# A four-layer ViT tower rewritten by halves of the tokens, in tiles of 128 consecutive tokens

**Trace summary.** One profiled execution on the slowest core, in us unless ns is written; L12 is line 12 of the kernel. 1 busy time (PEld: TensorE's weight loads), 2 busy tenths in 40 slices (PEclk: granted clock), 3 DMA queues, 4 the chain that ended last, 5 costly groups with the idle time before them and its releaser, 6 DMA issues. The chain is left out here.

```text
span 386.4 us, 4753 instructions; the slowest of 8 cores (383.9 to 386.8 us)
## 1 busy us (share of the span) xinstructions
PE 319.5 (83%) x1722; PEld 206.8 (54%) x1722; DVE 189.2 (49%) x611; ACT 119.6 (31%) x207; POOL 60.2 (16%) x64
## 2 busy tenths in 40 slices
PE   3969968997878764889986899889997998688990
PEld 3634968886435543433262679623245787576530
DVE  0166179904554537401454454441246997450665
ACT  1013226640604010575302444286422300305000
POOL 9132023543004114000011000200004002020000
PEclk9995979996998965999999999899999999858796
DMA  7993000000000000000000000000000000000001
GB/s 155 324 313 140 2 0 1 2 2 1 0 1 2 2 0 1 0 0 2 0 3 0 0 2 1 2 0 0 2 0 0 3 0 0 2 0 0 0 1 27
DMA packets 4870, 9.53 MB, mean 25 GB/s; under 512 B 1008, under 2 KB 3824, under 8 KB 4592
## 3 DMA queue, kind: packets, MB, share of 16 engines
q1 hardware_dynamic: 3488, 8.13, 6.8%
q10 hardware_dynamic: 1360, 1.11, 1.4%
HBM read 8.98 MB, written 0.26 MB: 24 GB/s over the span
## 5 line engine op out<-in xcount | busy, mean ns | idle before, releaser
L168 PE MATMUL banks<-zeros 128*128 128x256 f32 x292 | 80.9, 438 | 16.3 <-PEq L177 15.8
L168 PEld LDWEIGHTS banks<-zeros 128*128 128x128 f32 x292 | 62.9, 221 | 30.2 <-issue 18.9
L154 POOL TENSOR_TENSOR rs<-ve,halves 128x4 f32<-128x4 f32 x22 | 24.1, 1097 | 216.4 <-DVE ve L141 216.4
L447 PE MATMUL banks<-moe_xt,img_moe 64*128 64x512 f32 x152 | 41.3, 635 | 4.1 <-ACT moe_hid L649 1.8
L649 ACT ACTIVATE moe_hid<-banks,img_moe 128x1024 f32<-128x1024 f32 x32 | 35.0, 1113 | 18.8 <-PE banks L447 18.1
L693 PE MATMUL banks<-moe_hid,img_moe 128*64 128x512 f32 x128 | 31.0, 605 | 0.0
L447 PEld LDWEIGHTS banks<-moe_xt,img_moe 64*128 64x128 f32 x152 | 11.8, 185 | 25.6 <-ACT moe_hid L649 16.7
L618 DVE SCALAR_TENSOR_TENSOR moe_wy<-banks,img_moe,moe_cwb 128x1024 f32<-128x1024 f32 x6 | 7.7, 1284 | 33.1 <-PE banks L693 33.1
L693 PEld LDWEIGHTS banks<-moe_hid,img_moe 128*64 128x64 f32 x128 | 7.8, 136 | 19.9 <-issue 18.2
L1378 DVE SCALAR_TENSOR_TENSOR attn_p<-attn_e,attn_ws,attn_p 128x384 f32<-128x384 f32 x24 | 16.9, 704 | 0.7
L334 ACT ACTIVATE moe_xt<-banks 128x256 f32<-128x256 f32 x4 | 1.5, 385 | 49.8 <-PE banks L325 49.8
(11 more groups left out here) (275 smaller groups left out, 496.1 us busy)
## 6 DMA issues: line engine op xcount, KB each, us to landing
img_moe<-image_moe SPq DMA_DIRECT2D x2, 1582.0 KB, 19.9
img_moe<-image_moe SPq DMA_DIRECT2D x1, 937.0 KB, 24.4
img_moe<-image_moe SPq DMA_DIRECT2D x1, 710.0 KB, 13.4
raw<-x ACTq DMA_DIRECT2D x2, 256.0 KB, 9.1
raw<-x SPq DMA_DIRECT2D x2, 256.0 KB, 9.8
img_attn<-image_attn SPq DMA_DIRECT2D x1, 451.0 KB, 22.7
img_attn<-image_attn SPq DMA_DIRECT2D x1, 433.5 KB, 11.3
img_attn<-image_attn SPq DMA_DIRECT2D x1, 385.0 KB, 13.3
```

What stands on the lines that cost most here:

```text
L154: nc.gpsimd.tensor_tensor(part(mem.rs, g), part(mem.ve, g), part(mem.halves, g), ALU.pow).then_inc(sems["rstd_ready"], 1)
L168: nc.tensor.matmul(bank[:, 0:256], mem.zeros[:, 0:128], mem.zeros[:], start=True, stop=True)
L447: last = nc.tensor.matmul(banks[:, 512 * r:512 * r + 512], w1[rows_of(r), 128 * chunk:128 * chunk + 128], xt[rows_of(r), 0:512], start=Tru ...
```

**Old kernel.**

| what | before |
| --- | --- |
| median of the runs, us | 388.64 (387.65 to 400.12) |
| profiled execution, span, us | 386.4 (cores 383.9 to 386.8) |
| PE busy | 319.5 us, 83% |
| DVE busy | 189.2 us, 49% |
| ACT busy | 119.6 us, 31% |
| POOL busy | 60.2 us, 16% |
| `fill` matmuls (292 records) | 80.9 us of PE |
| mean granted TensorE clock, core 7 | 0.904 |

**Task.**

```
h = tok(x, W)                                  # patches of 16 in strides of 8, DFT, 64 features: 1024 tokens x 64
h = h + attn0(ln(h))   # 4 heads of 16, window of 64 keys, 4 shifted copies (0, 4, 8, 12), softmax, ALiBi
h = h + moe0(ln(h))    # 8 experts 64-64-64, gelu, top 2, residual of its own
h = h + attn1(ln(h))   # linear attention: elu(q)+1, elu(k)+1, 8 heads; layernorm; MLP 128-128-64; layernorm
h = h + moe1(ln(h))    # 8 experts 64-256-64, relu, top 2 of (scores + bias), all experts computed
h = h + attn2(ln(h))   # softmax(q k^T / 8) over all 1024 tokens, values are ln(h) itself
h = h + moe2(ln(h))    # as moe1, with gelu
h = h + attn3(ln(h))   # RWKV: three scans over the 1024 tokens (max, numerator, denominator); FFN 64-256-64
h = h + moe3(ln(h))    # 64-256 gelu shared, softmax gate, one of 8 projections 256-64, weighed by its probability
return h               # (8, 1024, 64) float32

# the top-2 MoE (moe1, moe2):
for e in range(8):
    out += combine[:, e] * (act(x @ W1[e] + b1[e]) @ W2[e] + b2[e])
```

**Modification.** The tokens are kept as slots of 128 consecutive tokens and every stage is written as a set of methods for a half g (four slots, 512 tokens). The stages are still separate programs with a barrier behind each, but tok and attn0 are one. Layernorms are shared (`Norms`). A matmul on a parity pair now has 256 columns instead of 512. Weights of small projections are block diagonal, so that both parities are multiplied at once.

- attn0: the value projection comes first and its result is shifted and summed (all 128 partitions); the windows of the sum are transposed. The factor of the first shift is divided out, so a group's mix has three operations instead of four.
- moe0, moe1, moe2: gates by half; in the wide ones the experts' outputs are copied to SBUF, transposed to token form, weighed by VectorE, and added by GpSimd.
- attn2: the mix takes two query tiles at once in channel form, then folds back.
- attn3: scans in four pieces of 256 instead of two of 512; numerator and part of the rest on GpSimd.
- moe3: halves one after the other; sums of eight experts by GpSimd in three additions instead of VectorE's reduce.
- The `fill` calls in attn3, in the loop of attn0, inside attn1 and before moe0's spread are gone; 7 stay at the start of moe0, attn1, moe1, attn2, moe2 and moe3, and 11 in the first block.

```diff
 # attn0, VectorE: one group of four windows
-                if k == 0:
-                    ins = nc.vector.tensor_scalar(p[:, n % 2], src, ws[:, 0:1], None, ALU.mult)
-                else:
-                    ins = nc.vector.scalar_tensor_tensor(p[:, n % 2], src, ws[:, k:k + 1], p[:, n % 2], ALU.mult, ALU.add)
+        self.nc.vector.scalar_tensor_tensor(p, src(k), self.ratio[:, k:k + 1], src(0) if k == 1 else p, ALU.mult, ALU.add
+                                            ).then_inc(self.S["mixing" if k < 3 else "mixed"], 1)   # k = 1, 2, 3
 # attn0, values
-            total = xs[:, 0:L]
-            nc.vector.tensor_tensor(total, shifted(0), shifted(1), ALU.add).then_inc(S["near_ready"], 1)
-            nc.vector.tensor_tensor(total, total, far[:], ALU.add).then_inc(S["xs_ready"], 1)
+        nc.vector.tensor_tensor(self.near[:, 4:n], self.vq[:, 4:n], self.vq[:, 0:n - 4], ALU.add).then_inc(S["near"], 1)
+        nc.vector.tensor_tensor(self.total[:, 0:512], self.near[:, SMAX:SMAX + 512], self.near[:, SMAX - 8:SMAX + 504], ALU.add
+                                ).then_inc(S["total"], 1)
...
 # attn0, TensorE
-            fill(nc, mem, SB[0], 8)
-            pe.wait_ge(S["xs_ready"], 1)
-            values(0)
-            values(1)
-            pe.wait_ge(S["q_ready"], 2)
-            pe.wait_ge(S["k_ready"], 2)
-            score(0)
+            st.turn(pe)
+            st.project(pe)
+            st.score(pe, 0)
+            st.windows(pe, 0)
+            st.windows(pe, 1)
...
 # wide MoE, TensorE
+    def hidden(self, pe, g, n):
+        for e in range(2):
+            chunk = 4 * (n // 2) + 2 * e + n % 2
+            for r in range(2):
+                last = self.nc.tensor.matmul(self.HB[n % 2][:, 512 * r + 256 * e:512 * r + 256 * e + 256],
+                                             self.w1[rows_of(r), 128 * chunk:128 * chunk + 128],
+                                             self.xt[rows_of(r), 256 * g:256 * g + 256], start=True, stop=True)
+    def turn_back(self, pe, g, p):
+        pe.wait_ge(self.S["y_ready"], at + 1)
+        if at:
+            pe.wait_ge(self.S["weighed"], at)
+        for r in range(2):
+            for i in range(2):
+                last = self.nc.tensor.transpose(self.YT[:, 128 * (2 * i + r):128 * (2 * i + r) + 128],
+                                                self.ys[:, at % 2, 256 * r + 128 * i:256 * r + 128 * i + 128],
+                                                self.mem.ident[:])
+            for g in range(2):
+                for n in range(8):
+                    st.hidden(pe, g, n)
+                    if n in (2, 4, 6):
+                        st.second(pe, g, n // 2 - 1)
+                    if n in (3, 5, 7):
+                        st.turn_back(pe, g, n // 2 - 1)
+                st.second(pe, g, 3)
+                st.turn_back(pe, g, 3)
 # wide MoE, ScalarE: 512 elements to an eviction instead of 1024, and one copy of y to each pair of experts
+        for e in range(2):
+            self.nc.scalar.activation(self.hid[:, n % 4, e], self.HB[n % 2].rearrange("p (r x) -> p r x", r=2
+                                                                                    )[:, :, 256 * e:256 * e + 256],
+                                      ACT.Relu if self.relu else ACT.Gelu, bias=self.b1[:, chunk:chunk + 1])
...
 # attn2, TensorE: two query tiles at once
-                for c in range(TT):
-                    last = nc.tensor.matmul(TQ[u % 2][:, 0:C], pt[:, u % 2, 128 * c:128 * c + 128],
-                                            mem.xn[:, 2 * (c % 4) + c // 4, :], start=(c == 0), stop=(c == TT - 1))
+        for c in range(TT):
+            last = self.nc.tensor.matmul(self.O[rows_of(c % 2), 0:256], self.xn[:, 2 * (c % 4) + c // 4, :],
+                                         self.pt[:, m % 2, c].rearrange("p a q -> p (a q)"), start=(c < 2), stop=(c >= TT - 2))
...
 # attn3, TensorE: all of it, with no fill
+            for f in (st.turn, st.project, st.out, st.turn2, st.up):
+                for g in range(2):
+                    f(pe, g)
+            for g in range(2):
+                st.gate(pe, g)
+                st.down(pe, g)
 # moe3, TensorE
+            for g in range(2):
+                st.hidden(pe, g)          # g = 1 waits until the four products of g = 0 are weighed
+                st.score(pe, g)
+                for j in range(2):
+                    st.experts(pe, g, j)
+                st.turn_gates(pe, g)      # waits for the gates of this half
+                st.experts(pe, g, 2)
+                st.bias(pe, g)
+                st.experts(pe, g, 3)
```

More of the change, by code:

```diff
@@ new lines, in by_slot, with in_half, __init__ @@
+def by_slot(bank, width=C):
+    return bank[:, 0:4 * width].rearrange("p (t c) -> p t c", c=width)
+def in_half(buffer, g):
+    return buffer.rearrange("p (r x) -> p r x", r=2)[:, :, 256 * g:256 * g + 256]
+class Wide:
+    SEMS = ("turned", "xt_ready", "scored", "gate", "picked", "exp_ready", "weights_ready", "hidden", "hid_ready",
+            "second", "y_ready", "y_turned", "weighed", "paired", "kept")
+    def __init__(self, nc, mem, ctx, stage, norm, xn, S):
+        self.nc, self.mem, self.norm, self.xn, self.S = nc, mem, norm, xn, S
+        self.relu = stage == "moe1"
@@ new lines, in _ @@
+        @block.scalar
+        def _(act):
+            act.wait_ge(mem.loaded[stage], 16)
+            st.copy_xt(act, 0)
+            st.copy_xt(act, 1)
+            st.evict(act, 0, 0)
+            gate_half_scalar(nc, act, S, st.gate, 0)
+            gate_half_scalar(nc, act, S, st.gate, 1)
+            for p in range(1, 4):
+                st.evict(act, 0, p)
+            st.copy_cwt(act, 0)
+            st.copy_cwt(act, 1)
+            st.evict(act, 1, 0)
+            st.evict(act, 1, 1)
+            st.copy_ot(act, 0)
+            st.evict(act, 1, 2)
+            st.evict(act, 1, 3)
+            st.copy_ot(act, 1)
@@ new lines, in _ @@
+        @block.tensor
+        def _(pe):
+            pe.wait_ge(mem.loaded[stage], 16)
+            fill(nc, mem, mem.bank[2], 7)
+            for g in range(2):
+                st.turn(pe, g)
+            for g in range(2):
+                st.score(pe, g)
+            st.hidden(pe, 0, 0)
+            st.hidden(pe, 0, 1)
+            st.turn_gates(pe, 0)
+            st.turn_gates(pe, 1)
+            for p in range(4):
+                st.spread(pe, 0, p)
+            st.bias(pe, 0)
+            st.second(pe, 0, 0)
+            st.second(pe, 0, 1)
+            st.hidden(pe, 1, 0)
+            st.second(pe, 0, 2)
+            st.second(pe, 0, 3)
+            st.hidden(pe, 1, 1)
+            for p in range(4):
+                st.spread(pe, 1, p)
+            st.turn_back(pe, 0)
+            st.bias(pe, 1)
+            for p in range(4):
+                st.second(pe, 1, p)
+            st.turn_back(pe, 1)
@@ L638, in _ @@
+            for g in range(2):
+                st.merged_finish(dve, g)
+            for g in range(2):
+                st.down_stats(dve, g)
+            for g in range(2):
+                st.keep(dve, g)
         @block.scalar
@@ new lines, in _ @@
+        @block.tensor
+        def _(pe):
+            pe.wait_ge(mem.loaded[stage], 16)
+            fill(nc, mem, mem.bank[2], 7)
+            for f in (st.turn, st.keys, st.queries):
+                for g in range(2):
+                    f(pe, g)
+            st.score(pe, 0)
+            st.score(pe, 1)
+            for m in range(5):
+                if m < 3:
+                    st.score(pe, 2 * m + 2)
+                    st.score(pe, 2 * m + 3)
+                if m < 4:
+                    st.turn_p(pe, 2 * m)
+                if m:
+                    st.mix(pe, m - 1)
+                    st.fold(pe, m - 1)
+                if m < 4:
+                    st.turn_p(pe, 2 * m + 1)
@@ new lines, in block_last, with _ @@
+def block_last(nc, mem, stage):
+    with ExitStack() as ctx:
+        S = open_sems(nc, ctx, stage, Last.SEMS)
+        st = Last(nc, mem, ctx, mem.xn, S)
+        N = mem.norms
+        block = ctx.enter_context(nc.Block())
+        @block.gpsimd
+        def _(pool):
+            for g in range(2):
+                N.power(nc, pool, "moe3", g)
+            for at in range(TT):
+                for f in (st.pair_up, st.fold, st.last_sum, st.keep):
+                    f(pool, nc.gpsimd, at)
+        @block.vector
+        def _(dve):
+            st.own = Chain(dve, S["gate"])
+            for g in range(2):
+                N.stats(nc, dve, "moe3", g, slots_of(mem.h[:, 0], g))
+            for g in range(2):
+                N.finish(nc, dve, "moe3", g, slots_of(mem.xn, g))
+            for g in range(2):
+                st.gates(dve, g)
+                for j in range(4):
+                    st.weigh(dve, 4 * g + j)
+                    if j == 1:
+                        st.add_bias(dve, g)
+        @block.scalar
+        def _(act):
+            act.wait_ge(mem.loaded[stage], 16)
```

(79 more changed lines are left out.)

2883 lines of the change are left out of this document (1552 added, 1331 removed).

**After the run.** Run time went up by 2.6%.

The changed kernel took 398.53 us (median of 4 runs, 395.54 to 400.66). The kernel before on the same chip took 387.65, 388.64, 400.12 and 403.17 us. The ratio of the undisturbed runs is 1.026, 95% interval 1.017 to 1.036: against the executions of the kernel before in which no core's clock was held down, the changed kernel is slower by some 10 us. That it is slower is clear of the noise; whether by more than 2% is not, since the interval holds 2%. A pair of cores (0 and 1, 2 and 3, 4 and 5, 6 and 7) is often held at a granted clock of 0.81 for a part of the run; executions of the kernel before in which that happened are left out of the ratio, but no execution of the changed kernel was free of it.

A forecast was written before the change was run, and what follows sets the result against it. TensorE was taken to bound the wide MoEs and attention 2, a chain between engines the rest; -10 + 4 + 2 - 4 - 3 + 0 + 2 = -9 took 388.6 to about 379.5 us, between 368 and 391.

The forecast's parts named there:

- the two stages at +2 each: Small MoE and last MoE: each was forecast to become 2 us longer because of work in their second halves.
- Attention 0 gains 10 us: Attention 0: values off the path to the first maximum 7 us, 0.3 us a group, joined program 1 us; 10 in all.
- The small MoE loses 2 us: Small MoE: 2 us longer, because the second half's hidden layer can't run under the gates.
- Attention 1 saves 3 us: Attention 1: fewer, wider operations make it 3 us shorter.
- Each wide MoE loses 2 us: Wide MoEs: half-width matmuls, twice as many evictions and a gate chain in two halves cost 2 us each, 4 together.
- which the forecast had called equal: Wide MoEs: transposes replace the matmuls that spread and fold, at about equal cost.
- Attention 2 gains 4 us: Attention 2: the 15.1 us mix halves with its wide operand streamed; less fold and coarser pipeline, 4 us come off.
- the coarser pipeline: Attention 2: taken off the halved mix's gain together with the fold, leaving 4 us; no size of its own given.
- Attention 3 breaks even: Attention 3: shorter VectorE work against more scan pieces, hand-overs and a lower clock without zero matmuls; 0 us.
- The last MoE loses 2 us: Last MoE: 2 us longer, as the second half's hidden layer and gates come behind the first half's experts.
- The strongest way to a slower kernel: Half-width matmuls cost 5 us per wide MoE, low clock in attentions 1, 3 and behind: 393 us; slower by over 2%: 0.12.

**Why the prediction was wrong.**

The forecast was 379.5 us, 9 us under the kernel before; the changed kernel took 398.5, 10 us over it. Two causes make up these 19 us, about half each: a gain that didn't come, and a core whose clock is held down.

**Why the gain did not come: in the last MoE the halves run one behind the other, in the small one that and a lower clock, and this gave the attentions' gain back.** On one chip, cores with a free clock took 384.2 us with the kernel before and 385.2 us with the changed one, where the forecast had 9 us less. On such a core of the profiled execution attentions 0, 1 and 3 were 6.1, 3.9 and 2.0 us shorter, the small MoE 6.1 and the last one 4.5 us longer. For the last MoE a kernel shows it in which only the order of these two stages was changed, both halves' hidden layers being computed and evicted ahead of the gates: it took 392.4 us where the changed kernel took 397.1, and 379.0 us on cores with a free clock, 6.2 less than the changed kernel. There the last MoE fell from 46.2 and 46.6 to 40.0 and 39.9 us; the small one stayed at 30.5 for 30.8 and 31.5 us, while its clock fell from 0.83 and 0.81 to 0.70. With zero matmuls beside the new order it had a clock of 0.94 on one core and took 24.8 us, as before the change. The forecast had put the two stages at +2 each, 6.6 us too little. Its other misses nearly cancel on this core: 4 us too much from each of attentions 0 and 2, against 6 us too little from the wide MoEs, attentions 1 and 3 and the first stage.

**Why the time went up, the main cause of the measured 10 us: the slowest core is one whose clock is capped.** In each execution of the changed kernel some pairs of cores were capped: in the traces their granted clock reads 0.81, where it is 1.00 on the others, in dense stretches from some 15 or 20 us to some 172 to 179 us. On one chip capped cores took 394.2 us in place of 385.2; in one execution core 1 took 398.4 and core 3 385.8 us with the same program, and 9.4 us of that difference had built up by 205 us. The kernel before has executions without any such core, and by those (388 us) the ratio of 1.026 goes. On one chip 12 of 16 pairs were capped under the changed kernel and 5 of 28 under the kernel before. The 1.0 us between the free cores of the two kernels and the 9.0 us between free and capped ones of the changed kernel add up to the measured 10. Like with like the changed kernel is not 10 us slower: capped cores of the kernel before took 399.2 us on that chip, 5.0 more than those of the changed one, and the medians of the two kernels there were 397.94 and 397.11 us. Why the changed kernel is capped more often stays open. It isn't the missing zero matmuls alone: when they were taken out of the kernel before, 14 or 15 of 40 pairs were capped, against 22 of 52 with them on the same chip. In the changed kernel with the zeros put back it was 6 of 24 pairs there, with the small MoE reordered as well 11 of 20, with that order alone 10 of 16: too few to tell. No kernel was made to switch the cap by itself, so its cost is read from cores side by side, and not from an edit.

Step by step:

- *Attention 0 gains 10 us: 7 ahead of the first maximum, 0.3 in each group, 1 by the joined program.* It gained 6.1 on this core; on four free cores of two traces the stage took 59.2 to 63.7 us, for 68.4 before. The mechanism was right: the first maximum came 8.5 us sooner, and a group took 3.37 us for 3.63. What was left out lies behind the last maximum. There TensorE has most of the work (14.1 of 18.0 us busy), and without the zero matmuls it stood at a granted clock of 0.50 from 66 to 84 us, where the kernel before had 1.00: 24.6 us instead of 20.3. With the zeros put back the clock was 1.00 there and the tail 21.7 us, but the zeros ahead of the first score put the first maximum 16.7 us behind the start of the stage, for 14.1.
- *The small MoE loses 2 us, because its second half's hidden layer can't run under the gates.* The reason was right as far as it went, and the size was 6.1 us. From the first weighing to the last addition it was 14.8 us for 8.1: hidden matmuls, evictions, spreading of the gates and products of the second half all came behind the first half's. In the other order the stage took 29.7 to 31.8 us at a clock of 0.62 to 0.67, in place of 33.6 at 0.66 on a capped core. The step that was missing is TensorE's clock: on free cores of one chip the new order alone brought the stage from 30.8 and 31.5 us only to 30.6 and 30.5, with the clock at 0.70 for 0.83 and 0.81, and with zero matmuls as well the stage took 24.8 us at 0.94, 28.0 at 0.82 and 29.1 at 0.74.
- *Attention 1 saves 3 us.* It saved 3.9, at a clock of 0.73 for 0.77.
- *Each wide MoE loses 2 us.* On the core with a free clock they lost 0.2 and 1.1. The hidden layer's matmuls of half the width took 36.6 us in both together, where those of full width had taken 35.0 (twice 17.5), and the second layer's 31.2 for 31.0. But TensorE was busy for 43.3 us in the first of them where it had been for 46.2: the matmuls that spread the gates and folded the sum had taken 2.9 and 4.0 us in that stage and are gone, and the transposes, which the forecast had called equal, took 5.2. On capped cores the first wide MoE took 51.1 to 53.4 us.
- *Attention 2 gains 4 us, because its mix halves.* The mix did fall, from 15.1 to 7.8 us, and the fold cost 2.6. Seven steps between maxima took 19.3 us for 25.4. The step that failed is the coarser pipeline: half of 15.1 less the 4 us forecast leaves 3.5 us for it and the fold, so less than 1 us beside the fold's 2.6. Two query tiles at a time, and copy, fold and addition behind each mix, made the way from the last maximum to the end 14.4 us for 8.3. That cancelled all of it. The waits are read from the timelines; no kernel changed the number of tiles to a mix alone.
- *Attention 3 breaks even, with a lower clock without its zeros.* The clock fell, 0.61 for 0.92, and the stage still became 2.0 us shorter on this core (48.7 to 50.6 us on others, for 50.7). With the zeros put back it ran at 0.91 and took 50.0 us: TensorE's clock isn't what bounds the new form. In the kernel before the same zeros had been worth 1.4 us (52.1 without, 50.7 with them).
- *The last MoE loses 2 us, because the second half's hidden layer and gates come behind the first half's experts.* Again the reason was right, and the size was 4.5 us: the second half's hidden layer started 15.3 us behind the first's, and ScalarE went to and fro between two tables, four loads of 1.28 us for two. With both hidden layers ahead the stage took 40 us for 46 on one chip, with two table loads; how much of the 6 us the two loads saved are (2.6 us if each counts in full) was not told apart. The Trainium skill, ScalarE: Activation LUTs, in "What ACT_TABLE_LOAD costs", gives about 1,283 ns for a load; the trace agrees with its 1.28 us.
- *The strongest way to a slower kernel was 393 us, by half-width matmuls in the wide MoEs, 5 us in each, and a low clock in attentions 1 and 3.* The wide MoEs lost 0.2 and 1.1 us, and attentions 1 and 3 became shorter at their lower clocks. The low clock cost time behind attention 0's last maximum, in the small MoE, and by the cap.
- *Nothing in the sum stood for a difference between cores.* That is the largest term that was left out: 9.0 us on a capped core.

The range of 368 to 391 us rested on the work of one core at the clock of one trace, in which all eight cores had 0.898 to 0.904. The three times of before (387.65 to 400.12 us) showed that an execution can be 11.5 us longer; that the changed kernel might be so in every execution was left out.

**What to carry to other kernels.**

When a stage is cut into halves, issue the second half's early work ahead of the first half's chain of gates: written as a loop over halves two stages ran in series and became 6.1 and 4.5 us longer, and the mere reordering gave 6 to 7 us back. Then look at the clock of the reordered stage: in one of the two a lower clock took the gain back on free cores (30.5 us at 0.70, 24.8 at 0.94). Count a pipeline's steps and its tail apart, for twice a loop became faster here (by 1.8 us in attention 0, by 6.1 in attention 2) and its tail 4.3 and 6.1 us longer, the former in part by the clock. On eight cores the time is the slowest core's, so read the clock and span of every core in all executions before a comparison of one core by stages is taken for the kernel's, and compare capped cores with capped ones and free with free.

**What the runs showed of the hardware.**

- The granted clock had a third value beside 0.50 (1.2 GHz) and 1.00 (2.4 GHz): 0.81 on core 1 from 160 to 166 us, where core 3 had 1.00 and as much to do (5.69 and 5.55 us busy of 6). On core 1 it was there in the window from 22 to 26 us and still in that from 168 to 177, and it was gone in that from 180 to 203 us (1.00, TensorE busy for 20.5 of 23.0 us), in the midst of the densest matmuls of the kernel. Neither its start nor its end is tied to a stage: on core 4 of the kernel with the small MoE reordered, the clock read 1.00 up to 94 us, 0.81 from 95 to 97 and from 160 to 200 us, through the first wide MoE, and still 0.81 from 248 to 250 us, at the end of attention 2.
- The cap came by pairs of cores. Cores 0 and 1 had mean clocks of 0.794 and 0.777, cores 2 and 3 of the same die 0.835 and 0.835. The Trainium skill, TensorE: Matmul & The Clock Gate, in Part 1, "The HAM clock gate", tells of a peak-current limiter that takes a whole die to 13/16 of the clock once a third core of it runs dense matmuls, and holds it while the load lasts. The value agrees with the trace's 0.81 (13/16 is 0.8125). The rest does not: in that execution one pair of the die was at 0.81 and the other was not, and 0.81 was gone while TensorE was still busy for 20.5 of 23.0 us. The measurement decides. That the cap in these traces is this limiter isn't shown.
- Zero matmuls lengthened the capped cores of the changed kernel. On one chip, with the small MoE reordered in both, capped cores took 401.2 us with the zeros and 391.1 without, free cores 382.6 and 387.1. With the zeros put back alone, attention 0 took 71.9 to 73.4 us on capped cores, where it took 60.8 to 65.1 without. In the kernel before they did not: 397.6 us with them and 398.8 without.
- The lower clock may cost a stage nothing: attention 3 took 48.7 us at 0.61 and 50.0 at 0.91. Behind attention 0's last maximum it was 24.6 us long, most of it at 0.50, and 21.7 at 1.00 with the zeros put back. TensorE was busy for 19.1 of 48.7 us in the one and for 14.1 of 18.0 in the other; that the share of its work on the chain decides is an inference from these two.
